# Join stage reordered, idle products on TensorE, and the join and the experts in one block

## The diff under test

1. TensorE: in a group of the join, the products `mix` of the next group, which stood between the turns, come behind all turns and gates; eight idle products (`keep_going`, 128x256 float32, into a bank that nobody reads there) are put in, 3, 4 and 1 at three places.
2. ScalarE: the copies into the staging buffer are spread otherwise: three of a group come ahead of the square root, two behind it, and the last two are made while the next group is being normalized.
3. VectorE: `invert` of the next group comes inside `choose`, ahead of the slots and ahead of the wait for the scatters of the group before. That wait moves down to just before the writes that need it (`slot`, and the last column of `stage_x`).
4. The experts' work stands in the same block as the join, with no meeting of the engines between them. SyncE starts the weights of expert tiles 0 and 1 once the plan is there; it waits for all scatters ahead of the first rows. The slices of memory for the weights are dealt out otherwise.
5. TensorE makes nine idle products of 128x512 float32 (`WARM`) behind the plan's transposes, ahead of the first turn of expert rows.

The diff, cut; of the experts' functions, moved word for word, only what is new around them is shown:

```diff
@@ -1375,6 +1375,26 @@
+                w1_s = [big[:, 0:1024], big[:, 1024:2048], wkvT[:, 0, :], wkvT[:, 1, :]]
+                w1_s = [w.rearrange("p (c f) -> p c f", c=2) for w in w1_s]
+                w2_s = [big[:, 2048:3072].rearrange("p (c f) -> p c f", c=4), woutT, wq,
+                        big[:, 3072:4096].rearrange("p (c f) -> p c f", c=4)]
...
+                WARM = 9
@@ -1415,7 +1435,56 @@
+                        sp.wait_ge(plan_ready, 1)
+                        sp.wait_ge(x1_ready, TILES + 2)
+                        for s in range(2):
+                            weights(s, s)
+                        for i in range(G):
+                            sp.wait_ge(sent[i], 32 * GROUPS + COUNTED)
                         sp.wait_ge(filled, 16 * (EXPERTS + 1))
+                        for s in range(4):
+                            rows(s, s)
+                        weights(2, 2)
+
+                        def step(s, i):
+                            rows(s + i + 4, i)
+                            weights(s + i + 3, (i + 3) % 4)
+
+                        for i in range(4):
+                            step(0, i)
+                        with sp.Fori(1, STILES // 4 - 1) as h:
+                            for i in range(4):
+                                step(h * 4, i)
+                        for s in range(STILES // 4 * 4 - 4, STILES - 3):
+                            if s + 4 < STILES:
+                                rows(s + 4, s % 4)
+                            weights(s + 3, (s + 3) % 4)
 
@@ -1452,6 +1521,11 @@
+                        def keep_going(n):
+
+                            for _ in range(n):
+                                pe.matmul(bank[5][:, 0:C], ident[:, :], gamma_bc[:, :], start=True, stop=True)
@@ -1467,15 +1541,19 @@
                             for i in range(G):
                                 turn(g, i)
-                                if left > 0 and i + 2 < G:
-                                    mix(g + 1, i + 2)
                                 if i > 0:
                                     gates(g, i - 1)
                             gates(g, G - 1)
+                            if left > 0:
+                                for i in range(2, G):
+                                    mix(g + 1, i)
+                                keep_going(3)
                             if left > 1:
                                 mix(g + 2, 0)
                                 mix(g + 2, 1)
+                            keep_going(4)
                             rank(g)
+                            keep_going(1)
@@ -1490,6 +1568,60 @@
+                        pe.sem_inc(inT_ready, 2)
+                        pe.sem_inc(h_done, 2)
+                        pe.sem_inc(y_done, 2)
+                        pe.sem_inc(y_ready, 2)
...
+                        pe.wait_ge(js_in, 112)
+                        for _ in range(WARM):
+                            pe.matmul(bank[5][:, :], ident[:, :], b2_bc[:, 0:2 * C], start=True, stop=True)
+                        turn(0, 0)
+                        turn(1, 1)
+                        for i in range(4):
...
@@ -1511,27 +1643,51 @@
+                        SOON, LATER = G // 2, G - 2
+
+                        def group(g, first, more):
                             act.wait_ge(scaled, g + 1)
                             normed(g, 0)
                             normed(g, 1)
                             for i in range(G):
+                                if not first and LATER + i < G:
+                                    stage_(g - 1, (LATER + i,))
                                 if i + 2 < G:
                                     normed(g, i + 2)
                                 act.wait_ge(row2_turned, g * G + i + 1)
                                 act.copy(row2T[:, i % 2, :], bank[2 + i % 2][:, 0:C]).then_inc(row2T_ready, 1)
+                            stage_(g, range(SOON))
                             if more:
                                 root(g + 1)
-                            stage_(g, range(G // 2 + 1))
+                            stage_(g, range(SOON, LATER))
                             act.wait_ge(e_in, g + 1)
                             act.activation(gap[:, :], gap[:, :], ACT.Exp).then_inc(e_out, 1)
-                            stage_(g, range(G // 2 + 1, G))
 
                         root(0)
-                        group(0, True)
+                        group(0, True, True)
                         with act.Fori(1, GROUPS - 1) as g:
-                            group(g, True)
-                        group(GROUPS - 1, False)
+                            group(g, False, True)
+                        group(GROUPS - 1, False, False)
+                        stage_(GROUPS - 1, range(LATER, G))
...
+                        act.wait_ge(plan_ready, 1)
+                        act.wait_ge(b1_kept, 1)
+                        with by_two(act, 0, STILES) as s0:
+                            relu(s0, 0)
+                            relu(s0, 1)
@@ -1559,8 +1715,32 @@
...
@@ -1661,11 +1841,8 @@
                                 dve.wait_ge(masked, 2)
                             chosen.done(dve.tensor_tensor(both[:, 0:G, :], one[:, 0, :, :], one[:, 1, :, :], ALU.add))
                             dve.sem_inc(both_ready, 1)
-                            if not starts(g):
-                                for i in range(G):
-                                    dve.wait_ge(sent[i], 32 * g + COUNTED)
-                            for q in range(2):
-                                chosen.go(dve.tensor_copy(stage_x[:, :, q, C], dest[:, :, q]))
+                            if not last_group:
+                                invert(g + 1)
                             dve.wait_ge(ranked, g + 1)
                             chosen.done(dve.tensor_tensor(place[:, :, :], bank[6][:, 0:G * EXPERTS].rearrange("p (i e) -> p i e", e=EXPERTS),
                                                           over(carry[:, :], G), ALU.add))
@@ -1677,18 +1854,24 @@
                                 for q in range(2):
                                     dve.tensor_tensor(slot_f[:, q, G - 1:G], slot_f[:, q, G - 1:G], beyond[:, :], ALU.add).then_inc(masked, 1)
                                 dve.wait_ge(masked, 4)
-                            chosen.done(dve.tensor_copy(slot[:, :, :], slot_f[:, :, :]))
-                            chosen.done(dve.tensor_scalar(dest[:, :, :], dest[:, :, :], float(2 * P * G), None, ALU.add))
-                            dve.sem_inc(meta_ready, 1)
-
                             dve.wait_ge(e_out, g + 1)
                             chosen.done(dve.tensor_scalar(duo[:, 0, :], gap[:, :], 1.0, None, ALU.add))
                             chosen.done(dve.reciprocal(duo[:, 0, :], duo[:, 0, :]))
                             chosen.done(dve.tensor_tensor(duo[:, 1, :], duo[:, 0, :], gap[:, :], ALU.mult))
                             for q in range(2):
                                 chosen.go(dve.tensor_copy(share_f[:, bass.ds(g * G + q * TILES, G)], duo[:, q, :]))
-                            assert chosen.n == CHOICE, chosen.n
-                            chosen.at(chosen.base + CHOICE)
+
+                            if not starts(g):
+                                for i in range(G):
+                                    dve.wait_ge(sent[i], 32 * g + COUNTED)
+                            chosen.go(dve.tensor_copy(slot[:, :, :], slot_f[:, :, :]))
+                            for q in range(2):
+                                chosen.go(dve.tensor_copy(stage_x[:, :, q, C], dest[:, :, q]))
+                            dve.wait_ge(ch_dve, chosen.base + chosen.n)
+                            dve.sem_inc(meta_ready, 1)
+                            chosen.done(dve.tensor_scalar(dest[:, :, :], dest[:, :, :], float(2 * P * G), None, ALU.add))
+                            assert chosen.n == CHOICE + (0 if last_group else INVERT), chosen.n
+                            chosen.at(chosen.base + chosen.n)
 
                         share_f = share[:, :, :].rearrange("p q t -> p (q t)")
                         sweep(None, 0)
@@ -1699,7 +1882,6 @@
                             sweep(g, g + 1)
                             spread_of(g + 1)
                             choose(g)
-                            invert(g + 1)
 
                         group(0)
...
```

More of the change, by code:

```diff
@@ L1376, in build @@
                 fill_set, fill_at_set, filled = sem("fill_set"), sem("fill_at_set"), sem("filled")
+                w1_s = [big[:, 0:1024], big[:, 1024:2048], wkvT[:, 0, :], wkvT[:, 1, :]]
+                w1_s = [w.rearrange("p (c f) -> p c f", c=2) for w in w1_s]
+                w2_s = [big[:, 2048:3072].rearrange("p (c f) -> p c f", c=4), woutT, wq,
+                        big[:, 3072:4096].rearrange("p (c f) -> p c f", c=4)]
+                hid = big[:, 4096:5120].rearrange("p (b f s) -> p b f s", b=2, f=4)
```

(131 more changed lines are left out.)

134 lines of the change are left out of this document (11 added, 123 removed).

## What the kernel has to compute

```python
xn = layernorm(x)
x1 = x + gnn(xn, edges) + linear_attention(xn)   # the sum is the "join"
row2 = layernorm(x1)
logits = row2 @ gate_w + gate_b                  # 16 experts
top, idx = top_k(logits, 2); share = softmax(top)
h = relu(row2 @ w1[e] + b1[e])                   # 256 -> 512
y_e = h @ w2[e] + b2[e]                          # 512 -> 256
y = row2 + sum over the two chosen experts of share * y_e
out = x1 + layernorm(y) * gamma + beta
```

## Where the time went without the edit

| | |
|---|---|
| time, median of 3 (lowest to highest) | 1762.21 us (1760.7 to 1772.11) |
| the profiled execution: time, span | 1764.94 us, 1763.4 us |
| granted TensorE clock, mean | 0.936 of full |
| busy over the span: PE, DVE, ACT, POOL | 1489.2, 821.6, 594.0, 1002.7 us |
| join: rows scattered to `slots_x` (L1556) | x98, 998 ns each |
| experts: rows loaded (`region<-slots_x`) | x114, 128.5 KB, 3.4 us from issue to landing |
| experts: `hidden` L1837, PE MATMUL | x1824 in two groups, 278 and 275 ns each |

### Profiler output for the unedited kernel

How to read it: one execution, slowest core, us unless ns; L and a number is a source line. 1 busy time by engine, 2 the same in 40 slices (tenths; PEclk the granted TensorE clock), 3 DMA queues, 4 the chain that set the end, 5 groups by cost and what they waited for, 6 DMA issues and landing times. The chain is left out here.

```text
span 1763.4 us, 34203 instructions
## 1 busy us (share of the span) xinstructions
PE 1489.2 (84%) x9917; PEld 1206.7 (68%) x9917; DVE 821.6 (47%) x2055; ACT 594.0 (34%) x1620; POOL 1002.7 (57%) x1006
## 2 busy tenths in 40 slices
PE   2796988888885899999999976752799999999977
PEld 1663644545443788887787765541699999999966
DVE  5686444444435655655555267762122222222258
ACT  1683322222222333333332126662233233332343
POOL 4364777777777777777777705555233333333212
PEclk8798999999998999999999988875799999999988
DMA  9666666666665544455554544445757567848375
GB/s 318 214 209 190 172 173 176 177 172 175 176 167 152 135 134 134 134 138 138 137 142 131 152 142 143 153 139 126 242 167 245 177 216 253 281 162 270 118 254 183
DMA packets 180095, 313.67 MB, mean 178 GB/s; under 512 B 24342, under 2 KB 119961, under 8 KB 179632
## 3 DMA queue, kind: packets, MB, share of 16 engines
q0 software_dynamic: 51872, 162.28, 32.7%
q1 hardware_dynamic: 125776, 148.21, 26.1%
q10 hardware_dynamic: 2400, 2.62, 0.5%
HBM read 315.57 MB, written 60.78 MB: 213 GB/s over the span
## 5 line engine op out<-in xcount | busy, mean ns | idle before, releaser
L735 POOL DMA_INDIRECT got<-table,idx x627 | 674.5, 1076 | 209.1 <-issue 148.2
L841 PE MATMUL bank<-got,onehot 128*128 128x264 bf16 x1881 | 294.1, 279 | 68.6 <-DMA got<-table,idx 66.3
L890 PE MATMUL bank<-region,kvz 128*128 128x264 bf16 x2352 | 306.6, 276 | 0.0
L841 PEld LDWEIGHTS bank<-got,onehot 128*128 128x128 bf16 x1881 | 172.2, 98 | 156.7 <-DMA got<-table,idx 98.1
L1926 POOL DMA_INDIRECT moe_d<-region,goal x114 | 112.0, 983 | 291.5 <-DVE region L1906 288.0
L890 PEld LDWEIGHTS bank<-region,kvz 128*128 128x128 bf16 x2352 | 227.1, 98 | 28.6
L1881 ACT ACTIVATE region<-bank,b1T 128x128 f32<-128x128 f32 x456 | 130.4, 369 | 335.0 <-PE bank L1837 335.0
L768 ACT CAST kvz<-bank 128x392 bf16<-128x392 f32 x256 | 124.5, 486 | 282.8 <-PE bank L879 282.0
L1906 DVE TENSOR_TENSOR region<-bank,b_bc 128x256 f32<-128x256 f32 x114 | 48.4, 425 | 328.3 <-PE bank L1847 328.3
L850 PE MATMUL bank<-kvz,region 128*128 128x512 f32 x392 | 180.1, 603 | 6.8 <-DVEq L966 6.4
L1556 POOL DMA_INDIRECT slots_x<-region,slot x98 | 97.8, 998 | 108.0 <-ACT region L1508 64.8
(11 more groups left out here) (286 smaller groups left out, 2070.5 us busy)
## 6 DMA issues: line engine op xcount, KB each, us to landing
region<-in_L_ffn_w SPq DMA_DIRECT2D x116, 512.0 KB
kvz<-in_L_ffn_w SPq DMA_DIRECT2D x112, 512.0 KB
region<-slots_x SPq DMA_DIRECT2D x114, 128.5 KB, 3.4
region<-xnT_d SPq DMA_DIRECT2D x98, 128.0 KB, 2.3
region<-moe_d SPq DMA_DIRECT2D x24, 512.0 KB, 5.2
got<-table,idx POOLq DMA_INDIRECT x627, 3.3
table<-region SPq DMA_DIRECT2D x6, 1386.0 KB, 5.5
xnT_d<-xnT SPq DMA_DIRECT2D x49, 128.0 KB
```

Of the source, the lines that this page charges most:

```text
L735: pool.indirect_dma_start(got[:, i, :, :].rearrange("p q c -> p (q c)"), None, table, bass.IndirectOffsetOnAxis(ap=idx[:, u, i:i + 1], axis=0)
L841: m = pe.matmul(bank[u][:, 0:ROW], onehot[:, i, :], got[:, i, q, :], start=i == 0 and q == 0, stop=i == SLICES - 1 and q == PARTS - 1)
L890: m = pe.matmul(bank[4 + u][:, 0:ROW], pair_counts[u][:, t, :], parts[:, t, q, :], start=t == 0 and q == 0, stop=t == TILES - 1 and q == P ...
```

## Forecast, written ahead of the run

The prediction took the join to be bound by GpSimd's scatters and the gaps between groups. Savings of 7 (join), 13 (boundary) and 3 us (clock) made 23 us, so 1762 - 23 = 1739 us, range 1726 to 1754.

## Timing with the edit

The kernel now needs 0.6% more time.

| | before | changed |
|---|---|---|
| time, median of 14 each (lowest to highest) | 1763.34 us (1759.18 to 1772.11) | 1775.20 us (1771.45 to 1779.04) |
| ratio, 95% interval | | 1.006 (1.0047 to 1.0073) |
| profiled execution: time, span | 1764.94, 1763.4 us | 1771.45, 1769.7 us |
| granted TensorE clock, mean | 0.936 | 0.938 |
| scatters L1556 / L1712: idle time of GpSimd before them | 108.0 us | 128.5 us |

The account below looks back on a forecast made before the run.

Parts of the forecast that it names:

- The join, 7 us less predicted: Gaps between scatter groups: computing slots ahead of the wait leaves about 1.5 us behind the landing, saving 7 us.
- The boundary, 13 us less predicted: Last scatter to first expert product: without the engines' meeting, 19.8 us shrink to 7 us, saving 13 us.
- the landing of the last scatters, taken as 2 us: At the boundary: the last scatters land 2 us after they end, part of the 7 us expected to remain.
- The clock, 3 us predicted: Experts' first 20 us, at 0.70 of the clock: nine idle products should start them at a higher clock, saving 3 us.
- The rival named: Experts: extra products cost granted clock later, 0.92 instead of 1.00, losing about 38 us, giving 1777 us; no separate chance stated.

## Afterwards

### Why the prediction was wrong

The prediction was 1739 us: 7 us less in the join, 13 us less at the boundary between the join and the experts, 3 us from a warmer clock. The kernel took 1775.20 us against 1763.34 us.

**The main cause.** The products that sum a tile of the next group (`mix`) were put behind all seven turns and gates of the current one, and VectorE, which sums and chooses in every group, needs them before. In the changed kernel VectorE stood 5.40 us before the third tile of a group, its waits for these products grew from 8.8 to 32.2 us over the join, and a group took 27.6 us instead of 23.4. With those products put back between the turns, and everything else as changed, the kernel took 1759.57 us, 0.9958 of the kernel before instead of 1.006: 18 us less. With that move alone made to the kernel before it took 1.0151 of it. Both ways round, the place of these products carries the loss. The Trainium skill, "TensorE: Matmul & The Clock Gate", section "Step-by-step: what each phase is for", says that matrix products stay in program order; the trace agrees: the third tile's product began only when the last gate had ended (1127.13 against 1127.29 us, within the modelled ends), though VectorE was ready from about 1124.8 us.

The granted clock has a part in this loss. In a group of the kernel before it was 0.57 up to 1120 us and then 1.00; in the changed kernel it was 0.60 through the turns and gates (1116.5 to 1127 us) and 0.50 through the first two tiles' `mix` behind them (1127 to 1132 us). Those two tiles took 5.15 us (1127.13 to 1132.28), the next two, at full clock, 2.59 us (to 1134.87). So, as an estimate from these rows, some 2.6 us of the 6.3 us that VectorE waited for `mix` in this group are the slow clock; order and clock were not tried apart.

**The join, 7 us less predicted; it took 20.5 us more** (from VectorE's first operation in it to the end of the last scatter, 206.9 us before, 227.4 us changed). This step failed, in two places. It took GpSimd's idle gap of 5 us between two groups as what sets the pace, and so counted the slots' earlier computing as a gain. But VectorE had waited only 0.54 us for the scatters to land in three of the six groups that wait for them, and 1.60, 4.49 and 5.47 us in the others. In a group of 23.4 us (1112.12 to 1135.50) it was busy for 17.85 us, and its longest sum of waits for another engine was 2.0 us, for `mix`: the loop was VectorE's, with TensorE close behind, and GpSimd's gap was what was left over of it. The waits for the scatters did go, from 13.2 us over the join to 3.0 us, and the gaps shrank where they had been long: at the last group, where no tile was left to sum, from 5.18 to 3.04 us, and behind the load of b2 from 10.63 to 9.38 us. Second, the prediction named that TensorE took nearly as long as GpSimd, but put no price on the new order of its work, and that order cost more than all of this. Even with the order put back, the join took 211.4 us, 4.6 us more than before: VectorE waited 7.3 us in all, 1.60 us in one group, for ranking products that stood behind the idle products on TensorE. Without the eight idle products of a group as well, it took 208.9 us, 2.0 us more than before; VectorE then waited 0.92 us in a group for an exponential of ScalarE that its new order needs earlier. Neither of the two gave the 7 us.

**The boundary, 13 us less predicted, 7.5 us measured** (from the end of the last scatter to the first expert product, 19.8 us before, 12.3 us changed). The mechanism was right: GpSimd's idle time of 11.54 us up to the new block went, and so did TensorE's wait of 4.02 us for the first weights. Mis-sized was the landing of the last scatters, taken as 2 us; the rows were issued 7.8 us behind them. With the weights loaded late this was 3.5 us, but the wait for the weights came back, 4.11 us, and the kernel took 1776.56 us, no less. The Trainium skill, "DMA: Bandwidth & Descriptors", section "Issuing engines are not separate DMA queues", says that transfers started by ScalarE, SyncE and GpSimd run on the same 16 DMA engines and interleave. The trace agrees: with 2 MB of weights in flight the DMA share was 1.01 in the 14.7 us behind the idle products, and the rows were issued some 4 us later.

**The clock, 3 us predicted, nothing measured.** The nine idle products ahead of the experts ended at 1237.53 us, TensorE was then idle for 14.86 us, and the first expert work ran at a granted clock of 0.50, 1.2 GHz; without the nine the kernel took 1774.44 us, 1.0059 of before, the same. The prediction had the products running while scatters were still being issued and did not count the time from there to the first rows. Its 3 us were also read from a stretch that began 7.5 us ahead of the first expert product: from that product on the clock before was 0.82 over 12.46 us, so about 2.2 us, as an estimate, was all that there was to gain. The Trainium skill, "TensorE: Matmul & The Clock Gate", section "What's actually happening", says that a monitor sets the clock by how busy TensorE has been recently; the trace agrees with it here.

**The rival named, a lower clock during the experts (0.92 of full, 1777 us), did not happen**: from the first expert product to the end it was 515.9 us before and 516.0 us after, with a granted clock of 1.00 in every window from 1260 to 1600 us in both traces. The kernel did end slower, by another way, and that 1775.20 us lie close to the rival's 1777 us is chance.

### What to carry to other kernels

An idle gap of the engine that looks busiest is no price tag: before counting it, find which engine's loop is as long as the whole period, and what that engine waits for (here VectorE, which waited 0.54 us for the scatters in a usual group and 2.0 us for `mix`). When products move on an in-order engine, write down for each who needs it next and when; to have that engine busier is worth nothing if the work that others wait for goes to the back. Idle products that warm a clock have to end where the real work begins: with 14.86 us between them nothing was left here.

### What was not expected of the hardware

The granted clock of TensorE fell in the midst of a group, with no idle time longer than 1.23 us. In the changed kernel it was 0.99 from 1132 to 1142.5 us and 0.57 from 1144.4 to 1155 us, and TensorE's idle times around the change were 0.71, 0.50 and 1.23 us. Windows of the changed kernel where it falls:

```profile
1143.00:1144.50 1.50, 0.98 (x10) 0.58 (x10) 1.00 (x5) 0.65 (x2) 0.00 (x0) 1.00 0.00 0
1144.50:1146.50 2.00, 0.85 (x4) 0.41 (x4) 1.64 (x9) 2.00 (x6) 0.00 (x0) 0.83 0.00 0
1146.50:1148.50 2.00, 1.71 (x7) 1.31 (x8) 0.96 (x6) 2.00 (x7) 0.30 (x1) 0.50 0.00 0
```

It falls during the first turns, at 0.85 us busy in 2.00, and the gates then take 1.03 us for four records where at full clock (in the kernel with `mix` put back) they take 0.51 us. The eight idle products just ahead made no difference that counts: 0.57 with them, 0.52 without. (With `mix` back between the turns they did: 0.93 over a group with them, 0.85 without.) What in those 2 us lets it fall was not tried.

And it stayed low while TensorE was busy. Windows of one group, before (the first 7.5 us, then the rest) and changed (turns and gates, then the first `mix`):

```profile
1112.50:1120.00 7.50, 5.72 (x19) 4.41 (x19) 5.57 (x15) 4.04 (x11) 5.75 (x6) 0.57 0.55 164
1120.00:1136.00 16.00, 11.18 (x76) 9.78 (x75) 12.36 (x67) 11.42 (x30) 8.51 (x9) 1.00 0.48 153
...
1116.50:1127.00 10.50, 8.69 (x42) 7.84 (x42) 6.53 (x24) 8.22 (x23) 5.11 (x5) 0.60 0.31 100
1127.00:1132.00 5.00, 5.00 (x14) 4.01 (x14) 1.52 (x4) 3.24 (x8) 3.88 (x4) 0.50 0.35 114
```

With `mix` between the turns the clock was back at full by 1120 us; with the turns and gates by themselves it stayed at half until about 1132 us, although TensorE was busy (by its modelled ends) for all of the 10 us from 1122 to 1132 us. In the kernel before with `mix` alone moved behind the turns it was at half from 1132.6 to 1144.6 us, with TensorE busy for 11.95 of 12.00 us. Why is open.
